# Attention and a routed MLP on one core: first two batches normed by VectorE, seven half tiles in place of eight, the closing sums on two engines, and unread products behind nine heads

## The edit

VectorE writes the normed rows of the first two batches itself, in one operation for each half batch in place of two of GpSimd's for the batch, and takes the third bf16 part of both. The bias of these batches is added later. The statistics of the ramp, and the routing constants, stand at other places of VectorE's program, and SyncE issues the loads of x that ScalarE issued. ScalarE issues the first stack's loads of K behind another operation. Behind heads 7 to 15 of step 1 TensorE takes two further products, whose result nobody reads. The routed part has seven half tiles; the last expert's remainder takes a full tile. In the closing sums GpSimd still adds the two halves of every chunk and finishes the first eight chunks, VectorE adds the sums of the last eight to the residual, seven chunks can be in flight in place of three, and the last chunk is taken, finished and stored in two halves.

```diff
...
-    X_GROUPS = [(-3, 0, 1), (-3, 1, 2), (-3, 2, 6), (-3, 6, 10), (-3, 10, 18), (2, 18, 20), (4, 20, 22),
-                (6, 22, 24), (8, 24, 26), (10, 26, 28), (12, 28, 30), (14, 30, B)]
+    X_GROUPS = [(-3, 0, 1), (-3, 1, 2), (-3, 2, 6), (-3, 6, 10), (-3, 10, 18), (6, 18, 20), (8, 20, 22),
+                (10, 22, 24), (12, 24, 26), (14, 26, 28), (16, 28, 30), (18, 30, B)]
...
-    RAMP_STATS = {(-3, 8): (0, 1)}
-    RAMP_STATS.update({(-2, h): (h - 1,) for h in range(3, 9)})
-    RAMP_STATS.update({(-2, h): (h - 2,) for h in range(10, 14)})
-    RAMP_STATS.update({(-1, h): (h + 2,) for h in range(10, H)})
+    RAMP_STATS = {(-3, 8): (0, 1), (-2, 3): (2, 3), (-2, 10): (4,), (-2, 12): (5, 6, 7),
+                  (-1, 10): (8,), (-1, 13): (9, 10, 11)}
+    RAMP_STATS.update({(t, 10): (t + 12,) for t in range(6)})
+
+    RAMP = 2
+    RAMP_LO = {(-2, 11): 0, (-1, 11): 1}
...
     HALF_TILE = TILE // 2
-    BIG, SMALL = TOP_K * T // TILE, E
+    BIG, SMALL = TOP_K * T // TILE, E - 1
...
     V = 3
-    R = 3
+    R = 7
...
             SUMS.append(PRE + n)
+    LATE_BEHIND = {3: (0,), 4: (1, 2), 5: (3,), 6: (4, 5), 7: (6, 7)}
+
+    def whole(k):
+        return SUMS[k] < PRE
+
+    def late_before_own(n):
+        return next(r for r, taken in LATE_BEHIND.items() if n in taken) <= n + 1
+
+    def kind_before(k):
+        return sum(whole(i) == whole(k) for i in range(k))
...
     def small(j):
-        return j % 5 == 4
+        return j % 5 == 3 and j > 3
...
     def entry_of(j):
-        return BIG + j // 5 if small(j) else j - j // 5
+        return BIG + j // 5 - 1 if small(j) else j - max(0, (j - 4) // 5)
...
             load_group(sp, 1)
+            load_group(sp, 2)
...
                 sp.dma_start(w[:, :], src).then_inc(consts_loaded, 16)
+            for n in range(3, 5):
+                load_group(sp, n)
...
             for e in range(E):
-                fill_slots(sp.value_load(tail_row[0:1, e:e + 1], min_val=e * ROOM, max_val=e * ROOM + T), HALF_TILE)
+                fill_slots(sp.value_load(tail_row[0:1, e:e + 1], min_val=e * ROOM, max_val=e * ROOM + T),
+                           TILE if e == E - 1 else HALF_TILE)
...
             def load_parts(k):
-                wait(sp, sum_ready, k - R + 1)
+                if k >= R:
+                    wait(sp, early_added if whole(k - R) else late_added, kind_before(k - R) + 1)
                 for r in range(TOP_K):
-                    sp.dma_start(parts_in[:, k % R, r, :, :, :], chunk_rows(pair_rows, r * CHUNKS + SUMS[k])
+                    sp.dma_start(parts_in(k, r), chunk_rows(pair_rows, r * CHUNKS + SUMS[k])
...
             def store(k):
-                wait(sp, sum_ready, k + 1)
-                sp.dma_start(chunk_rows(out, SUMS[k]), x1_chunk(SUMS[k])).then_inc(out_stored, 16)
+                c = SUMS[k]
+                wait(sp, early_added if whole(k) else late_added, kind_before(k) + 1)
+                if not whole(k):
+                    sp.wait_ge(y_kept, TILES + c + 1)
+                sp.dma_start(chunk_rows(out, c), x1_chunk(c)).then_inc(out_stored, 16)
+
+            def store_half(n):
+                wait(sp, late_added, POST)
+                sp.wait_ge(half_kept, n + 1)
+                sp.dma_start(chunk_rows(out, CHUNKS - 1)[:, n, :, :], x1_chunk(CHUNKS - 1)[:, n, :, :]
+                             ).then_inc(out_stored, 16)
...
             added_all(sp)
-            for k in range(CHUNKS + 2):
-                if k < CHUNKS:
-                    load_parts(k)
-                if k >= 2:
-                    store(k - 2)
-            sp.wait_ge(out_stored, 16 * CHUNKS)
+            for k in range(R):
+                load_parts(k)
+            for stored, loaded in ((0, 7), (None, 9), (2, None), (1, 8), (4, 11), (3, 10), (5, 12), (6, 13), (8, 15), (7, 14),
+                                   (10, None), (9, None), (12, None), (11, None), (14, None), (13, None)):
+                if stored is not None:
+                    store(stored)
+                if loaded is not None:
+                    load_parts(loaded)
+            for n in range(2):
+                store_half(n)
+            sp.wait_ge(out_stored, 16 * (CHUNKS + 1))
...
             def normalise_in(b):
-                if not 0 <= b < B:
+                if not RAMP <= b < B:
...
                 wait(pool, xnT_done, b - 1)
-                wait(pool, centred1_ready, b + 1)
+                wait(pool, centred1_ready, b + 1 - RAMP)
...
                                    rstd1[:, b, :].unsqueeze(2).broadcast_to([P, QB, D]), ALU.mult).then_inc(xn1_ready, 1)
-                if b == 0:
+                add_bias(b)
+
+            def add_bias(b):
+                if b < RAMP:
                     pool.wait_ge(consts_loaded, 16 * 4)
+                    pool.wait_ge(xn1_ready, b + 1)
...
             def qk_lo(b):
-                if not 0 <= b < B:
+                if not RAMP <= b < B:
...
                 qk_lo(t + 2)
-                if t == -1:
+                if t == -2:
                     pool.memset(k_place[:, PLACES_AT_ONCE:], TWO_ONES).then_inc(rows_filled[1], 1)
+                    for b in range(RAMP):
+                        add_bias(b)
...
                 wait(pool, parts_loaded[k % R], 16 * TOP_K * (k // R + 1))
-                both = parts_in[:, k % R, 0, :, :, :]
-                pool.tensor_tensor(flat(both), flat(both), flat(parts_in[:, k % R, 1, :, :, :]),
+                pool.tensor_tensor(flat(parts_in(k, 0)), flat(parts_in(k, 0)), flat(parts_in(k, 1)),
                                    ALU.add).then_inc(pair_summed, 1)
-                wait(pool, pair_summed, k + 1)
-                c = SUMS[k]
-                wait(pool, y_kept, (c if c < PRE else TILES + c) + 1)
-                pool.tensor_tensor(flat(x1_chunk(c)), flat(x1_chunk(c)), flat(both), ALU.add).then_inc(sum_ready, 1)
+                if whole(k):
+                    c = SUMS[k]
+                    wait(pool, pair_summed, k + 1)
+                    wait(pool, y_kept, c + 1)
+                    pool.tensor_tensor(flat(x1_chunk(c)), flat(x1_chunk(c)), flat(parts_in(k, 0)),
+                                       ALU.add).then_inc(early_added, 1)
...
+
+            def stay_busy():
+                for n in range(2):
+                    pe.matmul(ps_st[0][:, n, :], ident_bf[:, :], k_stack[:, 0, 0, :], start=True, stop=True,
+                              skip_group_check=True)
...
                             scoresT(t - 2, h, q)
+                    if t == 1 and h >= 7:
+                        stay_busy()
...
                     wait(pe, y_kept, b + 1 - V)
+                to = ps_y(b) if b < ALL - 1 or q < Q // 2 else ps_last
                 for f in range(FC):
-                    last = pe.matmul(ps_y(b)[:, q, :], hid[b % V][:, f, q * P:(q + 1) * P],
+                    last = pe.matmul(to[:, q, :], hid[b % V][:, f, q * P:(q + 1) * P],
...
                                      start=f == 0, stop=f == FC - 1, skip_group_check=True)
+                if b == ALL - 1 and q == Q // 2 - 1:
+                    last.then_inc(half_done, 1)
...
         def _(act):
-            act.wait_ge(x_loaded[0], 16)
-            for n in range(2, 5):
-                load_group(act, n)
...
                         store_keys(act, 0)
-                    if t == -1 and h == ACT_AT["qk_hi"] + 1:
+                    if t == -1 and h == ACT_AT["qk_mid"] + 1:
...
                     mean_variance_in(b)
-                if b == 1:
-                    dve.memset(k_place[:, 0:PLACES_AT_ONCE], TWO_ONES).then_inc(rows_filled[0], 1)
+
+            def norm_first(b):
+                dve.wait_ge(rstd1_ready, b + 1)
+                for q in range(QB):
+                    last = dve.tensor_scalar(xn1[:, b, q, :], x1_all[:, b, q, :], mv1[:, b, q, 0:1], rstd1[:, b, q:q + 1],
+                                             ALU.subtract, ALU.mult)
+                last.then_inc(xn1_ready, 1)
+
+            def low_first(b):
+                dve.wait_ge(qk_mid_ready, b + 1)
+                dve.tensor_tensor(qk_parts[:, b % 2, 2, :, :], qk_rest[:, :, :],
+                                  qk_parts[:, b % 2, 1, :, :], ALU.subtract).then_inc(qk_lo_ready, 1)
...
                 table_link(dve.tensor_reduce(sums[0][:, 1, PAD:], over[:, :, :], AX.X, ALU.add))
-                table_link(dve.tensor_reduce(sums[0][:, 0, PAD:], over[:, :, :].rearrange("p e (m a) -> p e m a", a=2)[:, :, :, 1],
-                                             AX.X, ALU.add))
+                halves = over[:, :, :].rearrange("p e (m a) -> p e m a", a=2)
+                table_link(dve.tensor_reduce(sums[0][:, 0, PAD:PAD + E - 1], halves[:, 0:E - 1, :, 1], AX.X, ALU.add))
+                table_link(dve.tensor_reduce(sums[0][:, 0, PAD + E - 1:], halves[:, E - 1:E, :, 0], AX.X, ALU.add))
...
                                                     ALU.mult, ALU.add))
```

(49 more changed lines are left out.)

## The program it belongs to

```python
x = x + attention(layernorm(x))            # 32 batches of 256 tokens, width 128, 16 heads of 8
x = x + ffn(layernorm(x))

def ffn(x):                                # T = 8192 tokens
    probs = softmax(x @ router_w.T)        # 8 experts
    topk_p, topk_i = top_k(probs, 2)
    topk_w = topk_p / maximum(topk_p.sum(-1), 1e-9)
    out = 0
    for e in range(8):                     # d_ff = 512
        out += square(relu(x @ w_fc[e].T)) @ w_proj[e].T * combine[:, e]
    return out + square(relu(x @ shared_fc.T)) @ shared_proj.T
```

## Baseline

| | before |
|---|---|
| time, median of 3 | 868.3 us (868.24 to 869.63) |
| the profiled execution | 869.97 us, its span 867.9 us |
| PE busy | 819.1 us, 94% |
| DVE busy | 714.8 us, 82% |
| ACT busy | 558.0 us, 64% |
| POOL busy | 492.3 us, 57% |
| HBM, mean over the span | 137 GB/s |
| DMA busy share, 840 to 850 us | 0.93, 296 GB/s |
| granted clock, 50 to 60, 60 to 75, 850 to 868 us | 1.00, 0.89, 0.81 |

### Its profile

How to read it: one execution, slowest core, us unless ns; L and a number is a source line. 1 busy time by engine, 2 the same in 40 slices (tenths; PEclk the granted TensorE clock), 3 DMA queues, 4 the chain that set the end, 5 groups by cost and what they waited for, 6 DMA issues and landing times.

```text
span 867.9 us, 22367 instructions
## 1 busy us (share of the span) xinstructions
PE 819.1 (94%) x7600; PEld 555.5 (64%) x7600; DVE 714.8 (82%) x1806; ACT 558.0 (64%) x1164; POOL 492.3 (57%) x608
## 2 busy tenths in 40 slices
PE   2688999999999999999999997999999999999995
PEld 1233454454545555555444566899999999999995
DVE  5878999999999999999998657777777778777672
ACT  1147888888888888898888643454545545454441
POOL 6222426245676667776657774235645655564698
PEclk9999999999999999999999999999999999999998
DMA  5675545646564655556451112436555555553387
GB/s 161 145 161 125 125 112 125 147 109 150 124 157 126 138 138 125 152 127 157 127 139 52 44 40 74 143 113 180 157 170 166 178 165 159 173 162 118 104 278 232
DMA packets 108287, 120.97 MB, mean 139 GB/s; under 512 B 13008, under 2 KB 82960, under 8 KB 108176
## 3 DMA queue, kind: packets, MB, share of 16 engines
q1 hardware_dynamic: 96304, 98.29, 44.0%
q0 software_dynamic: 8704, 18.37, 6.1%
q10 hardware_dynamic: 3168, 2.88, 1.1%
HBM read 69.60 MB, written 49.10 MB: 137 GB/s over the span
## 4 chain that ended last, share of the span: by engine, by line
PE 82%; DVE 10%; issue 3%; POOL 2%; DMA 1%; ACT 1%; SPq 0%; POOLq 0%; DVEq 0%
PE ps_o L825 14%; PE ps_s L791 14%; PE ps_s L960 11%; PE ps_turn L976 7%; PE ps_o L976 7%; PE ps_st L976 6%; DVE neg_max L1265 4%; PE ps_st L960 4%; PE ps_st L814 3%; PE ps_shared L778 3%; PE ps_turn L765 2%; PE ps_turn L769 2%; PE ps_shared L937 2%; PE ps_turn L837 2%; PE ps_shared L860 2%
## 5 line engine op out<-in xcount | busy, mean ns | idle before, releaser
L1265 DVE TENSOR_REDUCE neg_max<-ps_s 128x2 f32<-128x512 f32 x512 | 336.7, 678 | 24.6 <-PE ps_s L791 20.3
L1052 ACT ACTIVATE prob_place<-ps_st 128x512 f32<-128x512 f32 x512 | 293.3, 602 | 52.8 <-PE ps_st L814 47.9
L728 POOL DMA_INDIRECT pair_rows<-y_place,mark_row x144 | 138.3, 960 | 126.2 <-DVE mark_row L1498 65.3
L791 PE MATMUL ps_s<-k_place,place 48*128 48x256 bf16 x1024 | 183.3, 283 | 18.6 <-DVE neg_max L1265 10.8
L814 PE MATMUL ps_st<-place,k_place 51*128 51x256 bf16 x1024 | 180.5, 276 | 0.2
L1124 ACT ACTIVATE k_place<-prob_place 128x512 f32<-128x512 f32 (+1 forms) x148 | 84.4, 597 | 107.8 <-DVE prob_place L1474 106.1
L654 POOL DMA_INDIRECT slot_rows<-row_place,choice_row x128 | 126.4, 987 | 46.8 <-issue 35.2
L825 PE MATMUL ps_o<-prob_place,v_aug 128*32 128x256 f32 x2048 | 144.7, 390 | 0.0
L791 PEld LDWEIGHTS ps_s<-k_place,place 48*128 48x128 bf16 x1024 | 66.4, 95 | 122.3 <-issue 57.1
L1474 DVE TENSOR_SCALAR prob_place<-ps_s 128x512 f32<-128x512 f32 (+1 forms) x165 | 105.9, 650 | 9.9 <-ACT k_place L1124 2.0
L960 PE MATMUL ps_s<-xT_parts,fc_parts 128*128 128x512 f32 (+1 forms) x360 | 84.5, 379 | 0.0
(11 more groups left out here) (177 smaller groups left out, 1418.3 us busy)
## 6 DMA issues: line engine op xcount, KB each, us to landing
k_parts<-qk_place SPq DMA_DIRECT2D x93, 128.0 KB
place<-q_parts SPq DMA_DIRECT2D x62, 192.0 KB, 3.7
k_place<-k_parts SPq DMA_DIRECT2D x62, 192.0 KB, 4.3
place<-in_w_fc SPq DMA_DIRECT2D x40, 256.0 KB, 3.2
place<-in_w_proj SPq DMA_DIRECT2D x40, 256.0 KB, 3.0
place<-slot_rows SPq DMA_DIRECT2D x32, 272.0 KB, 2.9
row_place<-pair_rows SPq DMA_DIRECT2D x32, 256.0 KB, 3.3
q_parts<-qk_place SPq DMA_DIRECT2D x32, 192.0 KB
```

The costliest lines, as they stand in the source:

```text
L728: pool.indirect_dma_start(out=pair_rows, out_offset=bass.IndirectOffsetOnAxis(mark_row[:, j % V, q:q + 1], 0), in_=y[:, j % V, q, :], in_o ...
L791: done = pe.matmul(ps_s[S_BANK[h]][:, q, :], q_stack[part, b % U, h // 2, q * P:(q + 1) * P], k_stack[part, b % U, h // 2, :], start=True, ...
L1052: act.activation(probs[:, other(h) % 8, :, :], ps_st[h % 2][:, :, :], ACT.Exp, scale=SCALE).then_inc(exp_done, 1)
L1265: dve.tensor_reduce(neg_max[:, b % 2, :, h], ps_s[S_BANK[h]][:, :, :], AX.X, ALU.max, negate=True).then_inc(max_done, 1)
```

## Measured

The kernel now needs 1.2% less time.

| | before | after |
|---|---|---|
| time, median of 4 runs each | 868.96 us (868.24 to 870.29) | 859.15 us (855.27 to 859.88) |
| ratio | | 0.9876, 95% interval 0.9843 to 0.9909 |
| the profiled execution | 869.97 us, span 867.9 us | 858.82 us, span 856.8 us |
| PE, DVE, ACT, POOL busy | 94%, 82%, 64%, 57% | 96%, 84%, 65%, 56% |
| end of TensorE's last product | 858.90 us | 854.11 us |

The kernel is 1.2% faster. The executions of the changed kernel lie in two groups: in this series three at 858.8 to 859.9 us and one at 855.3 us.

The account below looks back on a forecast made before the run. The prediction took a serial ramp, routed tiles with TensorE busy without a gap, and a GpSimd tail as bounds; 6 + 1 + 3.1 + 4.7 = 14.8 us of gain gave 853.5 us, range 848 to 860 us.

Parts of the forecast that it names:

- The ramp, 6 us predicted: Serial start up to the first row maxima: store and maxima come earlier, and later steps keep the gain of 6 us.
- The half tile, 3.1 us predicted: Routed tiles on TensorE: one half tile less saves 3.4 us, the table's extra link costs 0.3 us.
- The closing sums, 4.7 us predicted: Tail on GpSimd: without its backlog the end follows TensorE by some 3.3 us, saving 4 to 5 us.
- The unread products, 1 us of gain predicted: Attention steps 1 and 2: an earlier clock rise removes some 2 us of waits, the products cost about 1 us.
- the strongest way to a slower time: Step 1 and ramp: unread products bind TensorE without raising the clock, x loads delay first stacks; 870 us, slower 0.03.
- the loss of the ramp: Ramp: queued loads of x hold back the first stacks by more than the norm gains, so it loses 9 us.

## Looking back

### Why the prediction's range held, and which term of it failed

I said 853.5 us with a range of 848 to 860 us, and the kernel took 859.15 us, within a microsecond of the range's upper end and with two thirds of the forecast gain (9.8 of 14.8 us); a second series gave 855.71 us, 13.4 us less than the kernel before. I put it together from four terms.

The main cause of the gain is that three serial stretches lost work which another engine, or none, now does: the closing sums on GpSimd, the ramp up to the first scores, and one half tile on TensorE. Each part put alone into the kernel before shortened it: the closing sums from 870.02 to 863.48 us (6.5 us), the ramp to 864.55 us (5.5 us), the half tile to 866.70 us (3.3 us). The sum of 15.3 us is more than the 12.9 us that the three took together (857.16 us), though not by more than intervals of 1 to 2 us on each allow. In the profiles they add up: 6.1, 3.1 and 6.2 us of span, and 16.4 us together, 1 us of which is advance of the ramp that GpSimd's closing additions give back when the ramp is changed alone (two waits on loads, 0.50 and 0.72 us). The profiled executions of the ramp alone and of the three together were the fastest of their series.

**The ramp, 6 us predicted.** The first maxima came 6.5 us and step 1 came 6.1 us earlier. My three sizes (the first store of Q and K 4 us earlier, less 1.5 us for the loads of x in its queue, and 3 us for row maxima that no longer wait for statistics and casts) add up to 5.5 and not to 6, and each was off, so that the total is near by luck in part: the first store left 5.2 us earlier, not 4, and the loads of x on the same queue took back nothing, not 1.5 us, for from the store to the first scores it took 7.0 us before and 7.1 us after (7.4 us with the ramp alone). The wait for late statistics and casts gave 1.4 us more, not 3: from the first scores to the first maxima it is 2.1 us in place of 3.5. That the later steps keep the advance was right: with the ramp alone it grew to 7.9 us by step 4, and 0.6 us of it was lost later.

**The half tile, 3.1 us predicted.** Right in kind and near in size: I had 3.4 us for the tile less 0.3 us for the table's links. Between the same marks of the profiles the tile is 3.1 us, and the links cost 0.4 us, seen as a wait of TensorE that grew from 0.99 to 1.39 us, so 2.7 us of the two; with this part alone the kernel took 3.3 us less.

**The closing sums, 4.7 us predicted.** Right in kind, too small: I had 3.3 us for the stretch behind TensorE's last product and took off 1 us more; it went from 9.0 to 2.7 us, and TensorE's end slipped by some 0.5 us, because VectorE's additions delayed its rectifying (TensorE waits 0.36 us on ScalarE ahead of its last chunk). The 1 us was for pressure on the DMA engines. From 815 to 854 us they moved 297 GB/s in the changed kernel against 280 GB/s from 820 to 859 us before, and GpSimd still did not fall behind. On the engines' side the rows show the price of one addition of 128x512: 1.27 us on GpSimd, and 0.69 us on VectorE when no GpSimd addition runs, 1.76 us where a GpSimd addition runs beside it:

```profile
840.96 2.96 POOL L790 TENSOR_TENSOR place<-place 128x512 f32<-128x512 f32 x2
...
842.72 1.76 DVE L1582 TENSOR_TENSOR x_all<-x_all,row_place 128x512 f32<-128x512 f32 x1
```

The Trainium skill, GPSIMD Engine Reference, section Engine selection, has elementwise work with two inputs as about twice as slow on GpSimd as on VectorE; the undisturbed rows, 1.27 against 0.69 us, agree.

**The unread products, 1 us of gain predicted: this step failed.** I had assumed that they cost about 1 us in step 1 and bring the rise of the clock forward, with some 2 us of waits gone in step 2. In both profiles of the changed kernel they cost 2.6 us in step 1 (16.4 against 13.8 us without them) and brought no rise forward. A step of attention is taken from its first cast of the row maxima to that of the next step. The rise shows in the lengths of TensorE's score products, 0.39 to 0.42 us at the low level of the clock and 0.28 us at the full one:

| kernel | first score product of 0.28 us | step 1 | step 2 | step 3 |
|---|---|---|---|---|
| before | 62.7 us | 13.3 | 16.8 | 15.3 |
| before, with the ramp changed alone | 55.1 us | 13.8 | 15.4 | 14.0 |
| the changed one without the unread products | 54.9 us | 13.8 | 15.4 | 14.0 |
| the changed one | 57.3 us | 16.4 | 16.6 | 14.2 |
| the same, second profile | 59.4 us | 16.4 | 16.6 | 14.8 |
| before, with the unread products alone | 48.5 us | 13.3 | 14.1 | 14.6 |

The rows around the rise, of the kernel before, of the changed one without the unread products and of the changed one:

```profile
61.35 0.42 PE L791 MATMUL ps_s<-k_place,place 48*128 48x256 bf16 x1
...
62.71 0.28 PE L791 MATMUL ps_s<-k_place,place 48*128 48x256 bf16 x1
```

```profile
52.66 0.42 PE L846 MATMUL ps_s<-k_place,place 48*128 48x256 bf16 x1
...
54.86 0.28 PE L846 MATMUL ps_s<-k_place,place 48*128 48x256 bf16 x1
```

```profile
54.85 0.42 PE L846 MATMUL ps_s<-k_place,place 48*128 48x256 bf16 x1
...
57.30 0.28 PE L846 MATMUL ps_s<-k_place,place 48*128 48x256 bf16 x1
```

So the new ramp alone already has the clock up at 55 us, 6.2 us into step 2 where it was 8.5 us before, and its steps 2 and 3 are 2.6 us shorter. That is the kind of gain I had credited to the products; with them the rise came 6.1 and 7.9 us into step 2, and steps 2 and 3 lasted 1.3 and 2.0 us longer than without them. Step 4 began 3.9 us later than without them, in the second profile 4.9 us, though the kernel without them was profiled in an execution 3.5 us faster than the next of its series. I had named the cost without a rise as the strongest way to a slower time; this half of it came, and the loss of the ramp that stood beside it did not.

In the kernel before, the same products cost step 1 nothing and step 4 began 3.1 us earlier: in that profile the clock rose at 48 us, inside step 1, and then the products were short. So the same addition has two outcomes, and which comes goes with where the rise falls. These two kernels differ in the ramp too, so their profiles alone do not show whether the ramp or chance decides. That one kernel has both outcomes is argued from the groups of its executions: of nine of the changed kernel five took 854.3 to 855.8 us and four 858.7 to 859.9 us, and both that were profiled, of the slower group, have the late rise. The mean granted clock of the second series points the same way: 0.972 in the slower execution and 0.978 to 0.980 in the four faster ones, by an estimate from these means 10 to 14 us less at half clock. The start of that record differs by up to 6 us between profiles (0.50 from 18 us in one and from 24 us in another), so it does not account for all of this. That the faster group has the early rise was not seen in a profile. The medians with the products are 859.15 and 855.71 us in two series, and 857.16 us without them: against the kernel before in their own series that is 9.8 and 13.4 us less with them and 12.9 us without. So they are worth some 3 us or less either way, and which is better stays open.

The Trainium skill, TensorE: Matmul & The Clock Gate, section "Part 1: The HAM clock gate", states that the moment of the rise is not tied to the start of the kernel and differs from run to run. The rows agree, as far as two profiles of one kernel can: in the changed kernel the first short score product stands at 57.3 us in one and at 59.4 us in the other, with step 2 beginning at 51.2 and 51.5 us.

**What I did not have.** At the switch from attention to the tiles the first profile lost 1.5 us. 0.4 us of it is the table's links. The rest is the clock again: the 32 down-products of one shared chunk there took 6.62 us against 5.47 us before, with a granted clock of 0.50 from 522 to 528 us against 0.89. With the half tile alone they took 5.47 us, and 5.37 us in the second profile of the changed kernel, so the loss is no cost of any of the edits as such. Another 0.6 us went in attention between steps 17 and 20 (4.2 to 3.7 us ahead). It is a cost of the ramp's part: the ramp alone goes from 7.9 to 7.3 us ahead there, the whole change without the unread products from 8.1 to 7.5 us, and the second profile of the whole from 3.2 to 2.6 us, while the half tile alone, the closing sums alone and the unread products alone lose nothing. The loads and statistics of the last batches now come there, four steps later than before, and VectorE is busier in that stretch (97.03 us of 200 to 300 us against 96.43 us before); that these are the reason is argued from the profile.

### What to carry to other kernels

Read a stretch's backlog as a sum: an engine that is never idle from the first input to the end of the span, behind an engine that finished 9 us earlier, gave back 6.3 of these 9.0 us when another engine took a quarter of its work, and deeper buffers alone have nothing to give where it never waited for one. Work put in only to keep TensorE's clock up should be judged by many executions and by more than one profile, as here it was paid for in full where the clock was low, and its return went with when the rise came. A shorter first chain can bring the rise forward by itself (55 us in the two kernels with the new ramp and without such products, 61 to 63 us in the three with the old one). What a shorter first chain wins needs a look at what else ends the span, since the tail can give back a part of it (7.3 us at TensorE's last product and 6.1 us of span with the ramp alone).

### What the runs showed of the hardware that was not expected

The granted clock of a profile can read 1.00 where the matmuls run at the low level (1.2 GHz): the changed kernel's first profile has 1.00 from 44 to 62 us, its second 0.50 up to 58 us, and the unread pair of products takes 0.61 us in both. The second fits the durations. The kernel before reads 1.00 from 50 to 60 us as well, and its score products of 0.42 us up to 61.4 us and 0.28 us from 62.7 us on say that it ran at the low level there. So in the first tens of microseconds the level is better read from one matmul form, 0.61 or 0.39 us for the unread pair.

The clock fell again to 0.50 after the first rise in six of the eight profiles, between 64 and 70 us (near 64, 66 and 70 us in the changed kernel, the unread products alone and the kernel before), and TensorE had had a thin stretch of 0.8 to 1.3 us busy in 2 us before it. In the two kernels that had the new ramp without the unread products it did not fall (1.00 in every window from 56 to 74 us), though they had such a stretch too (0.85 and 1.08 us of 2, from 60 to 62 us). What tips it was not isolated.
